# Gathered rows as weights and one-hots moving in the last block of sums

**Trace summary.** The page is one execution under the profiler, slowest core; times in us unless marked ns, Lnnn a source line. Parts: engine busy times, 40 slices in busy tenths (PEclk is TensorE's granted clock), DMA queues, the critical chain, the costliest instruction groups (busy, mean ns, idle before and its releaser), DMA issues. The chain is left out here.

```text
span 4546.4 us, 122185 instructions
## 1 busy us (share of the span) xinstructions
PE 3411.1 (75%) x30053; PEld 2904.6 (64%) x30053; DVE 3492.8 (77%) x15234; ACT 924.8 (20%) x2597; POOL 3213.3 (71%) x3260
## 2 busy tenths in 40 slices
PE   0199999994257777777600999999999979999942
PEld 0077777764246666666500898999988967777731
DVE  4499999985279999999960988888888767777712
ACT  0055555553100000000000222222222211111100
POOL 0199999980777777777686777777777277777771
PEclk9999999995677767767655788888888899999955
DMA  2355555551367777777525334434434179999855
GB/s 110 103 163 163 162 162 163 163 148 65 81 171 210 211 208 210 210 209 210 162 82 157 104 105 106 109 105 106 106 108 107 38 252 301 300 305 303 292 154 140
DMA packets 514073, 745.92 MB, mean 164 GB/s; under 512 B 101045, under 2 KB 363306, under 8 KB 512848
## 3 DMA queue, kind: packets, MB, share of 16 engines
q1 hardware_dynamic: 278476, 396.39, 26.9%
q0 software_dynamic: 86048, 182.32, 17.9%
q10 hardware_dynamic: 149494, 166.69, 12.0%
HBM read 567.52 MB, written 177.38 MB: 164 GB/s over the span
## 5 line engine op out<-in xcount | busy, mean ns | idle before, releaser
L1029 POOL DMA_INDIRECT gath<-z_table,src_g x2225 | 2228.9, 1002 | 707.9 <-issue 669.3
L1111 PE MATMUL ps_q<-q_part,low_hot 128*128 128x98 bf16 x9375 | 714.0, 247 | 297.2 <-DVE low_hot L1143 285.2
L1111 PEld LDWEIGHTS ps_q<-q_part,low_hot 128*128 128x128 bf16 x9375 | 599.9, 120 | 411.4 <-DVE low_hot L1143 411.4
L1151 DVE SCALAR_TENSOR_TENSOR picked<-high_row,high_e,ps_q 128x98 bf16<-128x98 f32 x3125 | 786.6, 309 | 23.3 <-PE ps_q L1111 1.3
L1522 PE MATMUL ps_a<-high_hot,low_hot 128*128 128x98 f32 x4096 | 716.1, 333 | 42.8 <-ACT piece_a L1476 14.9
L1522 PEld LDWEIGHTS ps_a<-high_hot,low_hot 128*128 128x128 f32 x4096 | 638.4, 232 | 120.4 <-issue 39.5
L1565 DVE TENSOR_SCALAR high_hot<-count_row,digit_c,alpha_c 128x98 f32<-128x98 f32 x2048 | 694.3, 339 | 1.8 <-issue 1.7
L1761 PE MATMUL ps_w<-rows,hot 128*64 128x128 f32 x4500 | 594.4, 284 | 113.2 <-DMA rows<-stage 64.8
L1564 DVE TENSOR_SCALAR low_hot<-count_row,digit_c 128x128 f32<-128x128 f32 x2048 | 578.6, 283 | 120.1 <-PE ps_a L1522 101.4
L614 POOL TENSOR_TENSOR product<-edge_f,v_edge 128x320 f32<-128x320 f32 x630 | 655.1, 1072 | 5.1 <-DVE r_e L744 5.1
L1761 PEld LDWEIGHTS ps_w<-rows,hot 128*64 128x64 f32 x4500 | 500.8, 141 | 146.9 <-issue 84.1
(11 more groups left out here) (310 smaller groups left out, 2647.6 us busy)
## 6 DMA issues: line engine op xcount, KB each, us to landing
rows<-stage SPq DMA_DIRECT2D x456, 320.0 KB
edge_f<-in_ea ACTq DMA_DIRECT2D x636, 160.0 KB, 2.4
low_b<-lo_tab SPq DMA_DIRECT2D x625, 160.0 KB
stage<-gath SPq DMA_DIRECT2D x193, 320.0 KB
stage<-gath ACTq DMA_DIRECT2D x148, 320.0 KB
gath<-z_table,src_g POOLq DMA_INDIRECT x2225
stage<-gath POOLq DMA_DIRECT2D x104, 320.0 KB
ea<-in_ea SPq DMA_DIRECT2D x636, 40.0 KB, 2.0
```

The costliest lines, as they stand in the source:

```text
L1029: pool.indirect_dma_start(rows[:, j, :], None, z_table, bass.IndirectOffsetOnAxis(ap=src_g[:, t:t + 1], axis=0)).then_inc(rows_in, 16)
L1111: ins = pe.matmul(ps_q[u][:, j * HI:(j + 1) * HI], low_hot[:, u, j * P:(j + 1) * P], q_part[:, k, :], start=(k == 0), stop=(k == 2))
L1151: ins = v.scalar_tensor_tensor(out=picked[:, u, j, :], in0=high_row[:, :], scalar=high_e[:, bass.ds(t, 1)], in1=ps_q[u][:, j * HI:(j + 1) ...
```

**Starting point.**

- time, median of 3 runs: 4544.63 us (4527.52 to 4547.49)
- the profiled execution: 4547.99 us, span 4546.4 us
- busy over the span: PE 75%, VectorE 77%, ScalarE 20%, GpSimd 71%
- in 4200 to 4300 us: PE 92.73, PEld 77.95, VectorE 77.39, ScalarE 17.52, GpSimd 78.31 us
- the DMA engines in the same 100 us: 0.93 busy, 305 GB/s

**Task.**

```python
def _L1_gnn_ref(feats_node, feats_edge, Wn, We, Wa, src, dst):
    ...
    alpha = ex / jnp.where(s[dst] == 0, 1.0, s[dst])
    h = jax.ops.segment_sum(alpha[:, None] * z_src, dst, num_segments=n_nodes)
    return h
h = jnp.maximum(_layernorm(x, axis=-1), 0.0)
x = x + _L1_gnn_ref(h, edge_attr_64, L1_gnn_Wn, L1_gnn_We, L1_gnn_Wa, src, dst)
```

**Modification.** The matmuls of a step take the gathered rows (128 edges x 128 features) as weights and the one-hots (128 edges x 64 nodes) as the moving data, so that the sum comes out as 128 features x 64 nodes. The ScalarE copy, the transposes, their buffers and semaphores are taken out. The PSUM ring for the result has six banks in place of three and three, and TensorE waits for the VectorE addition of six steps before.

```diff
@@ -1619,10 +1619,7 @@
                 hot = tensor(c, "hot1", [P, TRING, TILES, W])
                 piece_h = tensor(c, "piece_h", [P, D])
                 piece_i = tensor(c, "piece_i", [P, 1], I32)
-                window = tensor(c, "window", [W, THALF, D])
-                ps_s = [bank(c, f"ps_w{i}", 512, W) for i in range(THALF)]
-                ps_d = [bank(c, f"ps_d{i}") for i in range(THALF)]
-                copied, turned = sem(c, "copied"), sem(c, "turned1")
+                ps_d = [bank(c, f"ps_d{i}") for i in range(TRING)]
                 const1, zeroed, ready = sem(c, "const1"), sem(c, "zeroed1"), sem(c, "ready")
                 rows_in = [sem(c, f"rows_in{u}") for u in range(TRING)]
                 equal_set, hot_set, summed, added = (sem(c, n) for n in ("equal_set", "hot_set2", "summed1", "added1"))
@@ -1729,45 +1726,23 @@
                         pool.wait_ge(piece_added, i * 16 + (SURE * 16 + 16))
                         alone(pool)
 
-                @block.scalar
-                def _(act):
-                    n = tail_iterations(act)
-                    with act.Fori(0, n) as i:
-                        for u in range(TRING):
-                            s = i * TRING + u
-
-                            act.wait_ge(summed, s + 1)
-                            act.activation(window[:, u % THALF, :], ps_s[u % THALF][:, 0:D], ACT.Copy).then_inc(copied, 1)
-
                 @block.tensor
                 def _(pe):
                     n = tail_iterations(pe)
-
-                    def turn(s, u):
-
-                        pe.wait_ge(copied, s + 1)
-                        pe.wait_ge(added, s + 1)
-                        alone(pe)
-                        pe.transpose(ps_d[u % THALF][:, 0:W], window[:, u % THALF, :], ident[0:W, 0:W]).then_inc(turned, 1)
-
-                    pe.sem_inc(turned, 1)
-                    pe.sem_inc(added, 1)
                     with pe.Fori(0, n) as i:
                         for u in range(TRING):
                             s = i * TRING + u
                             pe.wait_ge(rows_in[u], i * 16 + 16)
                             pe.wait_ge(hot_set, s + 1)
+                            pe.wait_ge(added, s + 1)
                             for j in range(TILES):
-                                ins = pe.matmul(ps_s[u % THALF][:, 0:D], hot[:, u, j, :], rows[:, u, j, :],
+                                ins = pe.matmul(ps_d[u][:, 0:W], rows[:, u, j, :], hot[:, u, j, :],
                                                 start=(j == 0), stop=(j == TILES - 1))
                             ins.then_inc(summed, 1)
-                            if u:
-                                turn(s - 1, u - 1)
-                        turn(i * TRING + (TRING - 1), TRING - 1)
 
                 @block.vector
                 def _(v):
-                    v.sem_inc(added, THALF - 1)
+                    v.sem_inc(added, TRING)
                     v.memset(h_t[:, 0:n_pad // 2], 0.0).then_inc(zeroed, 1)
                     v.wait_ge(zeroed, 2)
                     v.wait_ge(const1, 1)
@@ -1788,9 +1763,9 @@
 
                     def add(s, u, b):
 
-                        v.wait_ge(turned, s + 2)
-                        v.wait_ge(added, s + THALF)
-                        v.tensor_tensor(h_t[:, bass.ds(b, W)], h_t[:, bass.ds(b, W)], ps_d[u % THALF][:, 0:W], ALU.add).then_inc(added, 1)
+                        v.wait_ge(summed, s + 1)
+                        v.wait_ge(added, s + TRING)
+                        v.tensor_tensor(h_t[:, bass.ds(b, W)], h_t[:, bass.ds(b, W)], ps_d[u][:, 0:W], ALU.add).then_inc(added, 1)
 
                     for u in range(THALF):
                         equal(u, G0 + u, G0 + u)
```

**Forecast.** The prediction took GpSimd's gathers and piece additions to bound the block; up to 40 us saved over 430 steps would end in a longer wait, leaving 0 to 2 us on the path: 4543 us, from 4526 to 4558 us.

**After the run.** Change in run time: +2.5%.

| | before | changed |
|---|---|---|
| median | 4542.27 us (4527.52 to 4547.49, 4 runs) | 4650.6 us (4644.69 to 4665.15, 4 runs) |
| ratio to before | | 1.0249, 95% interval 1.0213 to 1.0284 |
| span of the profiled execution | 4546.4 us | 4642.9 us |
| the block of the change, first GpSimd instruction to first load of the closing block | 3648.15 to 4504.60: 856.5 us | 3627.44 to 4601.35: 973.9 us |
| the closing block, to the end of the span | 41.8 us | 41.6 us |

The change made the kernel slower, by some 108 us at the median. In the two profiled executions the block grew by 117.5 us. The code ahead of it is the same in both, but took 20.7 us less in the profiled execution of the changed kernel; 117.5 - 20.7 - 0.2 is the difference of 96.5 us between the spans.

What follows compares the result with a forecast made beforehand.

Steps and rivals of the forecast that it cites:

- GpSimd ends the block: End of the block: GpSimd gathers until 4419 us, adds pieces until 4498 us, and the closing block starts behind that.
- Ten records cost 1.1 to 1.4 us a step: TensorE in each step: the ten matmul records stay and need 1.1 to 1.4 us.
- The price, 0.113 us a record: TensorE's matmul records: net cost of each, taken from the nearest row with 128x128 weights, 353.4 / 3136.
- The likeliest case runs at full clock: Whole block: steps of 1.1 to 1.4 us on TensorE, time within 0.5% of before, chance 86%.
- the strongest way to the other side: TensorE, less busy, gets half clock in a third of the steps, 2.4 us each; sums finish at 4575 us; slower 7%.
- the price of 0.244 us: TensorE's records at half clock: cost of each where it waited, 18.55 us for 76 records.
- VectorE's floor of about 1.45 us a step: VectorE in each step: 1.19 us busy plus 0.24 us issuing, so a step falls by at most 0.09 us.
- GpSimd gathers at 1.35 us each whatever TensorE does: GpSimd near the end of the block: gathers came at 1.35 us each, five to a group, independent of TensorE.
- gives back 0 to 2 us: On the path: GpSimd's instructions unchanged, fewer loaded gathers may return 1 us; in all nothing, 0 to 2 us.

**Why the prediction was wrong.**

The main cause of the measured outcome: the changed matmuls, with 64 columns moving behind a 128-column weight load, are granted half of TensorE's clock for the whole block (0.50, the level of 1.2 GHz, in place of 1.00, 2.4 GHz). The clock was 0.50 in every stretch of it against 1.00 before (as long as TensorE had groups in stock), a record took 960.3 / 4500 = 0.213 us, a step 2.13 us, and TensorE, which had waited for GpSimd, became the engine that ends the block. With the same kernel moving each one-hot twice, 128 columns in place of 64, the second half into columns that nobody reads, the clock was 1.00 and the time 0.9968 of before (0.9953 to 0.9983), against 1.0249 (1.0213 to 1.0284) for the change. That the moving side of the records decides the clock is shown by this; why a record of this form doesn't hold it is not.

- **"GpSimd ends the block" was right for the kernel before, and holds while the clock does.** In the kernel before, GpSimd's last piece was added at 4498 us and the closing block began at 4504.60. With 128 columns moving the last piece was issued at 4477.40 us and the closing block began at 4485.46. In the changed kernel GpSimd was through at 4501.25 us, and the closing block began at 4601.35.
- **"Ten records cost 1.1 to 1.4 us a step" on TensorE is the step that failed: they took 2.13 us, more than VectorE's step and GpSimd's gathering could hide.** The price, 0.113 us a record, came from a row with 128 columns moving as well as 128 loaded. As cycles it was nearly right: with 100 matmuls of 128 moving columns put ahead of the first step, so that the block was entered at full clock, the new form took 0.1075 us a record while the clock was 1.00. As time it was not, since the form of the record changed the clock. The prediction kept the clock that the old form had been granted, and a record took twice as long.
- **"The likeliest case runs at full clock" was mis-weighed.** Half clock was named as the strongest way to the other side, but as something that would befall a third of the steps because TensorE would be less busy, with 4575 us and a chance of 7%. It befell all 450 steps, with TensorE 100% busy. Its sum was off too: 150 steps of 2.4 us and 300 of 1.45 make 795 us, which from 3657 us ends at 4452 us, ahead of GpSimd's 4498; to end 30 us behind GpSimd, about 230 of the 450 steps had to run at half clock. And a waiting TensorE was not the only sign of half clock in the trace of before. In the block ahead, whose f32 records load 128 columns and move 98, the clock held 1.00 while they came 38 in 4 us; when VectorE, busy without a gap, let through only some 20 in 4 us, it fell, with TensorE busy by the profile for about 3.9 us of every 4 and its weight load for 2.8, and at 0.50 both are busy for all 4 (windows of the kernel before):

```profile
3576.00:3580.00 4.00, 4.00 (x38) 4.00 (x38) 4.00 (x20) 2.08 (x5) 0.00 (x0) 1.00 0.00 0
3588.00:3592.00 4.00, 3.90 (x20) 2.79 (x19) 4.00 (x20) 1.30 (x3) 0.00 (x0) 1.00 0.00 0
3592.00:3596.00 4.00, 3.90 (x20) 2.78 (x18) 4.00 (x20) 0.99 (x2) 0.00 (x0) 0.93 0.00 0
3596.00:3600.00 4.00, 4.00 (x20) 3.99 (x19) 4.00 (x19) 0.99 (x2) 0.00 (x0) 0.50 0.00 0
```

So the trace of before had shown that a busy share near 100% doesn't answer for the clock; that the form of the record alone can halve it for a whole block, only the runs showed. With the clock at 0.50 throughout and the price of 0.244 us that the prediction had for it, the sum would have been 450 steps of 2.4 us, and slower without doubt; the measured price was 0.213 us.

- **"VectorE's floor of about 1.45 us a step" held.** With 128 columns moving and the clock at 1.00 the steps came 1.46 us apart, TensorE waiting 57.3 us in 550 for one-hots and VectorE never for sums.
- **That GpSimd gathers at 1.35 us each whatever TensorE does, and gives back 0 to 2 us, did not hold.** The 1.35 us is the pace of the stretch where TensorE had caught up (74 gathers from 4310 to 4410 us); from 3700 to 4250 us, beside a TensorE at work, 370 gathers came 550 / 370 = 1.49 us apart. From the start of the block to its last piece GpSimd took 849.9 us before, 873.8 us in the changed kernel and 836.2 us with 128 columns moving, so at full clock the change gives back more than 2 us. With 128 columns moving, the block took 4485.46 - 3642.80 = 842.7 us, against 856.5 us before. Nearly all of that is GpSimd's gathering: its last group was stored 757.2 us into the block, in place of 770.8. In the same 550 us it issued 379 gathers, and the kernel before 370. The kernel that moves the rows as before and only drops copy and transpose (it adds half of each sum, unturned) issued 383 and measured 0.9969 (0.9956 to 0.9982). So the work taken out is worth 0.3% when the clock is kept. Why the gathers come closer together isn't settled: both kernels have no ScalarE copies, but neither has the changed kernel, which issued 365 in such 550 us, so that alone isn't it.

The Trainium skill, "TensorE: Matmul & The Clock Gate", section "What's actually happening", says that the default state is throttled and activity releases the throttle, and it gives the 2.4 GHz level to a busy engine. The traces agree for a waiting TensorE (busy 18.55 of 50 us from 4350 to 4400 us of the kernel before, at 0.50), but the block of the changed kernel is against reading "busy" off the profile: 960 us busy without a gap at 0.50. There the measurement decides. The same page of the Trainium skill, section "LDWEIGHTS (loading the stationary operand)", has the load take its columns divided by 1.2, in ns, whatever the rows; the estimate from it for 128 columns is 107 ns. The new records agree at a clock of 1.00 (0.1075 us) and take twice that at 0.50 (0.213 us).

**What to carry to other kernels.**

Before the operands of a matmul are swapped to save a transpose, look at which of the two sides fills the record: here the swap made a record no longer at full clock (0.1075 us back to back; the old form took 453.1 / 3569 = 0.127 us net between 3700 and 4250 us), but it put the 128 columns on the weight side and the 64 on the moving side, and the granted clock halved. A cheap test is to move the same data twice into unread columns of the bank, which here, where VectorE set the pace at full clock, cost nothing and took the kernel from 1.0249 to 0.9968 of the time before. A term priced from a row at a clock of 1.00 has to be priced at 0.50 too, and where the two fall on different sides of the present bound, the clock is the question of the prediction and not its footnote.

**What the runs showed of the hardware.**

- TensorE can be 100% busy by the profile for 960 us and be granted 0.50 all the time. With 64 columns moving and 128 loaded per record this is so, and with 128 moving and 128 loaded (1.00), or 128 moving and 64 loaded (1.00), it isn't. Narrow records can stand in a stream that holds full clock: in the first layer, where ten of 64 columns moving and 65 loaded alternate with two of 320 moving and 128 loaded, TensorE was busy for 98.12 us from 700 to 800 us of the kernel before, at 1.00. Whether the number of moving columns or their share beside the load decides, no run tells apart.
- Full clock doesn't keep itself: with the block entered at 1.00, the records of 64 moving columns were at 0.54 on average 10 to 30 us after the first step, with one wait of 1.17 us where the clock fell, and then at 0.50 for over 900 us, busy without a gap. The records of 98 moving columns in the block ahead came back from 0.50 within 8 us (20 records from 3444 to 3448 us at 0.50, 35 in the next 4 us at 0.91).
- Entered at full clock, at 1.00 an f32 record of 128 loaded and 64 moving columns takes 0.1075 us; the added matmuls with 128 of both ran 47 records in 5 us, 0.106 us each. So at this clock the narrower moving side makes a record no shorter.
